# Graph stage of a GNN and expert-FFN kernel: kept blocks come by plain DMA and are turned by TensorE instead of by a DMA transpose

### What does this kernel compute?

```python
# 6250 nodes with 256 features; 106250 edges: 50000 pairs in both directions and a loop on each node
src = concatenate([_s, _d, loop]); dst = concatenate([_d, _s, loop])      # then sorted by dst
def _L0_gnn_ref(verts, edges, w0_w, w0_b, w1_w, w1_b):
    verts_w0 = verts @ w0_w.T + w0_b            # 256 wide
    verts_w1 = verts @ w1_w.T + w1_b            # 128 wide
    src = concatenate([edges[:, 1], edges[:, 0]]); dst = concatenate([edges[:, 0], edges[:, 1]])
    neighbor_sums = segment_sum(verts_w1[src], dst, num_segments=6250)
    return verts_w0 + pad(neighbor_sums, 128 more columns)
x = x + _L0_gnn_ref(_layernorm(x), stack([src, dst], axis=1), ...)
x = x + _L0_ffn_ref(_layernorm(x), ...)   # gelu layer of 1024, softmax gate of 8, the argmax expert's product
```

### What does the change do?

The DMA transpose goes. The same rows of `kept` are fetched by a plain DMA into `fetched` (three buffers), PE turns them tile by tile into a half of `win_ps`, and ACT copies that to `turned` (two buffers in place of four). Each fetched block is one more numbered item of `win_ps`; it is turned two blocks ahead of its use. A block now has six pieces instead of five.

```diff
-FETCHED = 4
+FETCHED = 3
+TURNED = 2
+LEAD = 2
-PIECES = 5
+PIECES = 6
+FETCH_PIECE = 3
+def turned_by(piece):
+    c, which = piece // PIECES, piece % PIECES
+    ahead = [("fetched", n) for n in range(LEAD)] if piece == 0 else []
+    if which == 0:
+        return ahead + [("block", c)]
+    return [("fetched", c + LEAD)] if which == FETCH_PIECE and c + LEAD < len(BLOCKS) else []
...
-        turned = sb("turned", [P, FETCHED, BLOCK, BN], f16)
+        fetched = sb("fetched", [P, FETCHED, CT, BLOCK, P], f16)
+        turned = sb("turned", [P, TURNED, BLOCK, BN], f16)
@@ SP
                         if c >= FETCHED:
-                            sp.wait_ge(added, c - FETCHED + 1)
+                            sp.wait_ge(item_ok, ITEMS["fetched", c - FETCHED] + 1)
...
-                        sp.dma_start_transpose(turned[:, c % FETCHED, 0:n, 0:wide],
-                                               kept[band * BN:band * BN + wide, t * P:(t + n) * P]).then_inc(turned_in[c % FETCHED], 16)
+                        sp.dma_start(fetched[:, c % FETCHED, 0:tiles_in(band), 0:n, :].rearrange("p k t l -> p k (t l)"),
+                                     kept[band * BN:band * BN + wide, t * P:(t + n) * P].rearrange("(k p) n -> p k n", p=P)
+                                     ).then_inc(fetched_in[c % FETCHED], 16)
@@ DVE, add(c)
-                        dve.wait_ge(turned_in[c % FETCHED], (c // FETCHED + 1) * 16)
+                        dve.wait_ge(item_read, ITEMS["fetched", c] + 1)
                         v = counts[:, band % 2, t:t + n, 0:wide]
-                        nc.vector.tensor_tensor(v, v, turned[:, c % FETCHED, 0:n, 0:wide], ALU.add).then_inc(added, 1)
+                        nc.vector.tensor_tensor(v, v, turned[:, c % TURNED, 0:n, 0:wide], ALU.add).then_inc(added, 1)
@@ ACT
+                    def read_fetched(c):
+                        band, t, n = BLOCKS[c]
+                        wide, at = tiles_in(band) * P, ITEMS["fetched", c]
+                        act.wait_ge(item_ok, at + 1)
+                        if c >= TURNED:
+                            act.wait_ge(added, c - TURNED + 1)
+                        nc.scalar.copy(turned[:, c % TURNED, 0:n, 0:wide],
+                                       halves(at)[:, 0:BLOCK * BN].rearrange("p (t n) -> p t n", t=BLOCK)[:, 0:n, 0:wide]
+                                       ).then_inc(item_read, 1)
@@ PE
+                    def turn_fetched(c):
+                        band, t, n = BLOCKS[c]
+                        at = ITEMS["fetched", c]
+                        pe.wait_ge(fetched_in[c % FETCHED], (c // FETCHED + 1) * 16)
+                        free(at)
+                        to = halves(at)[:, 0:BLOCK * BN].rearrange("p (t n) -> p t n", t=BLOCK)
+                        for u in range(n):
+                            for k in range(tiles_in(band)):
+                                last = nc.tensor.transpose(to[:, u, k * P:(k + 1) * P], fetched[:, c % FETCHED, k, u, :], ident_h[:, :])
+                        last.then_inc(item_ok, 1)
...
@@ PE, block_part(c, which)
-                            if which == 0:
-                                turn_block(c)
-                            if which in (1, 3) and c >= LAG_BACK:
-                                to_sources(c - LAG_BACK, which // 3)
+                            for what, n in turned_by(c * PIECES + which):
+                                if what == "block":
+                                    turn_block(n)
+                                else:
+                                    turn_fetched(n)
+                            if which in (1, 4) and c >= LAG_BACK:
+                                to_sources(c - LAG_BACK, which // 4)
...
-                            if which == 4 and count > half:
+                            if which == 5 and count > half:
```

More of the change, by code:

```diff
@@ L103, in number_items @@
     for band in range(-1, BANDS):
-        c, to = (BLOCKS_TO[band], BLOCKS_TO[band + 1]) if band >= 0 else (0, 0)
+        piece, to = (PIECES * BLOCKS_TO[band], PIECES * BLOCKS_TO[band + 1]) if band >= 0 else (0, 0)
         n = quads_in(band + 1) if band + 1 < BANDS else 0
@@ L114, in number_items @@
                 item("diagonal", band)
[L115 to L120, removed]
+            while band >= 0 and piece - PIECES * BLOCKS_TO[band] < pieces_upto(band, i):
+                for what in turned_by(piece):
+                    item(*what)
+                piece += 1
+        while piece < to:
+            for what in turned_by(piece):
+                item(*what)
+            piece += 1
     return numbers
@@ L600, in graph @@
         edge_in = [sem(f"edge_in{s}") for s in range(RING)]
-        turned_in = [sem(f"turned_in{s}") for s in range(FETCHED)]
+        fetched_in = [sem(f"fetched_in{s}") for s in range(FETCHED)]
         kept_out = [sem("kept_out0"), sem("kept_out1")]
@@ L607, in graph @@
         end_own, count_ok, total_ok, more_ok = sem("end_own"), sem("count_ok"), sem("total_ok"), sem("more_ok")
-        used = [*turned_in, *kept_out, code_own, code_ok, hot_ok, item_ok, item_read,
+        used = [*fetched_in, *kept_out, code_own, code_ok, hot_ok, item_ok, item_read,
                 added, diag_added, src_ok, src_added, dst_ok, dst_added, end_own, count_ok, total_ok, more_ok]
@@ L799, in read_block, with read_turned @@
                                        ).then_inc(item_read, 1)
+                    def read_fetched(c):
[7 more added lines that the diff above has]
+                                       ).then_inc(item_read, 1)
+                    def read_turned(piece):
+                        for what, c in turned_by(piece):
+                            if what == "block":
+                                read_block(c)
+                            else:
+                                read_fetched(c)
                     def read_diagonal(band):
@@ L829, in _ @@
                                 read_diagonal(band)
[L830 to L835, removed]
+                            while band >= 0 and piece - PIECES * BLOCKS_TO[band] < pieces_upto(band, i):
+                                read_turned(piece)
+                                piece += 1
+                        while piece < to:
+                            read_turned(piece)
+                            piece += 1
                         if n:
```

### What does the profiler show before the change?

One profiled execution on the slowest core, in us unless ns is written; L12 is line 12 of the kernel. 1 busy time (PEld: TensorE's weight loads), 2 busy tenths in 40 slices (PEclk: granted clock), 3 DMA queues, 4 the chain that ended last, 5 costly groups with the idle time before them and its releaser, 6 DMA issues. The chain is left out here.

```text
span 1279.1 us, 19183 instructions
## 1 busy us (share of the span) xinstructions
PE 1120.2 (88%) x7080; PEld 766.5 (60%) x7080; DVE 790.8 (62%) x1414; ACT 653.6 (51%) x800; POOL 192.0 (15%) x185
## 2 busy tenths in 40 slices
PE   5893668888889999999995999999993599999995
PEld 3562345555566666666654455555552588888884
DVE  5986999999888888787656444343326633333331
ACT  3462999888787777777642454545442011111110
POOL 3456010100000000000000000000000244444421
PEclk9996999999999999999998999999996799999998
DMA  9233597676555555445523356554232275555510
GB/s 278 76 116 99 156 281 200 159 195 159 137 136 101 133 127 118 103 91 106 102 46 113 128 187 204 190 190 173 109 131 83 81 296 190 178 174 174 179 70 14
DMA packets 253177, 184.94 MB, mean 145 GB/s; under 512 B 154131, under 2 KB 236820, under 8 KB 252960
## 3 DMA queue, kind: packets, MB, share of 16 engines
q1 hardware_dynamic: 192160, 98.40, 28.6%
q0 software_dynamic: 11984, 46.72, 10.8%
q10 hardware_dynamic: 48944, 38.60, 9.9%
HBM read 64.82 MB, written 82.84 MB: 115 GB/s over the span
## 5 line engine op out<-in xcount | busy, mean ns | idle before, releaser
L783 ACT CAST counts<-win_ps 128x980 f16<-128x980 f32 (+1 forms) x311 | 294.7, 979 | 79.7 <-PE win_ps L864 76.8
L864 PE MATMUL win_ps<-col_hot,src_hot 128*128 128x245 f16 x1258 | 193.7, 278 | 37.6 <-ACT counts L783 25.4
L1553 PE MATMUL down<-wd,HT 128*128 x896 | 203.8, 381 | 0.0
L681 DVE TENSOR_TENSOR col_hot<-cols,codes 128x1960 f16<-128x1960 f16 x164 | 192.7, 1175 | 0.0
L1392 PE MATMUL r_up<-r_xT,w 128*128 128x512 f32 (+1 forms) x416 | 185.9, 572 | 0.0
L1553 PEld LDWEIGHTS down<-wd,HT 128*128 128x128 f32 x896 | 167.1, 192 | 20.5
L875 PE MATMUL dst_ps<-counts,v1p 128*128 128x384 f16 (+1 forms) x914 | 176.5, 316 | 0.6 <-DVE counts L696 0.6
L864 PEld LDWEIGHTS win_ps<-col_hot,src_hot 128*128 128x128 f16 x1258 | 113.9, 99 | 105.1 <-issue 28.1
L1530 ACT COPY HT<-e_tps 128x512 f32<-128x512 f32 x56 | 32.8, 585 | 253.9 <-PE e_tps L1541 253.9
L797 ACT COPY turned_back<-win_ps 128x1536 f16<-128x1536 f16 (+3 forms) x108 | 137.7, 1275 | 45.1 <-PE win_ps L891 43.3
L915 PE MATMUL src_ps<-turned_back,v1p 128*128 128x512 f16 (+3 forms) x600 | 156.7, 366 | 0.7 <-DVE sumT L705 0.6
(11 more groups left out here) (196 smaller groups left out, 1167.2 us busy)
## 6 DMA issues: line engine op xcount, KB each, us to landing
rows<-r_work SPq DMA_DIRECT2D x24, 1024.0 KB, 4.0
wd<-in_Wd SPq DMA_DIRECT2D x8, 1024.0 KB, 7.2
X<-in_x SPq DMA_DIRECT2D x12, 512.0 KB, 8.9
residual<-X SPq DMA_DIRECT2D x12, 512.0 KB, 2.9
rows<-r_work SPq DMA_DIRECT2D x9, 512.0 KB, 3.4
kept<-counts ACTq DMA_DIRECT2D x1, 4416.0 KB, 15.4
kept<-counts ACTq DMA_DIRECT2D x1, 4128.0 KB, 15.9
r_work<-residual SPq DMA_DIRECT2D x8, 512.0 KB, 5.0
```

Source lines behind the costliest of these rows:

```text
L681: nc.vector.tensor_tensor(col_hot[:, s, :, :, :], cols[:, :, :].unsqueeze(1).to_broadcast([P, BATCH // PAIR, WCOL, PAIR]), each(1, WCOL), ...
L783: last = nc.scalar.copy(counts[:, band % 2, :, at:at + full * WIN].rearrange("p h (w r) -> p h w r", r=WIN), win_ps[:, n % 2, 0:full, 0:WC ...
L864: last = nc.tensor.matmul(win_ps[:, n % 2, w, 0:WCOL], src_hot[:, b % HOTS, pair, :, half], col_hot[:, b % HOTS, pair, :, half], start=Tru ...
L1553: last = nc.tensor.matmul(down[:, n % 3, 0:D], HT[:, n % 3, j, :], wd[:, j, ds(e * D, D)], start=(j == 0), stop=(j == KH - 1))
```

### What were the times without the change?

| | before |
|---|---|
| median of 3 runs | 1281.62 us (1279.94 to 1282.54) |
| profiled execution's own time | 1280.89 us |
| its span in the profile | 1279.1 us |
| PE busy | 1120.2 us (88%) |
| DVE busy | 790.8 us (62%) |
| ACT busy | 653.6 us (51%) |
| mean granted TensorE clock | 0.962 |
| `turned<-kept` DMA transposes | 108, issued from 154.6 to 680.1 us, median 3.8 us to landing |

### Faster or slower?

New time over old: 1.0788, so slower.

The changed kernel takes 1381.82 us (median of 4 runs, 1380.97 to 1382.25) against 1280.78 us for the kernel before in the same session: a ratio of 1.0788, 95% interval 1.0769 to 1.0807. The forecast was 1354 us, with a range of 1336 to 1376.

What follows compares the result with a forecast made beforehand. PE, DVE and ACT were taken as nearly full from about 155 to 690 us, PE alone bounding from 420 to 660. Terms of 3, 17, 47 and 7 us, together about 73, gave 1354 us, range 1336 to 1376.

Steps and rivals of the forecast that it cites:

- The sum: Graph stage, about 155 to 690 us: new PE and ACT work spread like the existing block work adds about 73 us.
- Nobody waited for the DMA transposes, so next to nothing is gained: Whole run: DVE idles 0.7 us before additions that ended on the transposes' landing, so removing 108 gains next to nothing.
- The way to a faster kernel: the DMA transposes slow memory or the engines: Rival: without small-packet transposes, quads, additions and products shorten by more than the added work; about 1265 us; chance faster 0.03.
- The new work is 80.5 us of TensorE and 137.7 us of ScalarE: Second turn of the blocks: 1128 more PE transposes take 80.5 us, 108 more ACT copies 137.7 us.
- From 160 to 240 us ScalarE's new copies cost about 3 us: From 160 to 240 us: ACT comes to 80.0 us of work, about 3 us more time.
- From 240 to 420 us the busy times are summed and divided by a filling of 97%: 17 us: From 240 to 420 us: ACT reaches 190.7 us, PE 184.2; at 97% filling 197 us, 17 more.
- From 420 us on TensorE alone bounds and has 45 us more to do, and the last band costs 7: 54 us: From 420 to 660 us: PE reaches 276.1 us, at 96% filling 287, 47 more; last band's chain about 7 more.

### Why was the prediction right in its direction and too small?

A band is here the time from one store of `kept` to the next. Band 1 is the one from 158.4 to 179.8 us in the kernel before, bands 4 to 9 run there from 228.3 to 414.8 us and bands 10 to 14 from there to 625.0 us.

**The main cause.** A fetched block that TensorE turns has to pass through one of the two halves of `win_ps`, the PSUM tile that quads, turned blocks and diagonals already share in one order, and ScalarE has to empty that half before the next user of it can start. This handing over costs time even when there is next to no work in it. Of the 101 us, 41 are the bulk of this work, 43 the extra handovers and 17 the rest, in the order in which they were taken away. With all but one transpose of each fetched block and all but 64 elements per lane of each copy left out (from the eleventh block on), the kernel still took 1341.3 us, 40.5 less than the changed kernel's 1381.8. With no turn, no copy and no place in `win_ps` at all for these blocks it took 1298.1 us, another 43.2 less. The remaining 17 us, to the 1280.8 us of the kernel before, are about 16 us in band 1, most of it one stall, and 8 us in bands 2 to 4, less the 7 us by which bands 5 to 14 are shorter in that run than before. That run differs there from the kernel before in the order of the pieces, in one fetch buffer fewer and in the kind of DMA.

**The steps that failed.** The sum put the stretch from 160 to 240 us at 3 us, and bands 1 to 3 grew by 22. It put the stretch from 240 to 420 us at 17 us, and bands 4 to 9 grew by 28. It put the rest at 54 us, and 52 were measured. So it had the wait of TensorE for a fetch at nothing, and it had the middle filled to 97% with no price for handing over a half of `win_ps`.

**Nobody waited for the DMA transposes, so next to nothing is gained. Right.** The kernel before, with its transposing fetches replaced by plain ones and nothing else new, took 1279.0 us, a ratio of 0.9991 (0.9981 to 1.0001). The median time to land was 3.8 us transposing and 3.4 us plain. The Trainium skill says on the page Advanced Engine Details and Errata, section X-Bar Transpose (TRN2), that "TRN2 transpose DMAs are as fast as regular DMAs"; in these two medians the plain one is a tenth shorter, and in the kernel's time the two can't be told apart.

**The way to a faster kernel: the DMA transposes slow memory or the engines. It did not happen.** The same run excludes it to within 2.4 us: bands 5 to 14 took 371.1 us with either kind of fetch, and VectorE's additions kept their length (0.95 us).

**The new work is 80.5 us of TensorE and 137.7 us of ScalarE. Right in size.** The trace after shows 81.0 and 137.7 us. How much of it counts was another matter. On top of the kernel with one transpose and 64 copied elements for each of these blocks, the full copies alone cost 17.6 us (1358.9 against 1341.3), the full turns alone 32.6 (1373.8), and both 40.5. The rest fell into time in which the engine was idle: in bands 5 to 14 the full turns made TensorE's busy time 40.7 us longer and the stretch 24.5, the full copies made ScalarE's busy time 81.1 us longer and the stretch 16.3.

**From 160 to 240 us ScalarE's new copies cost about 3 us. Wrong, and the largest miss.** Bands 1 to 3 grew by 22 us, and 17 of them stand in band 1, which has one block: it grew from 21.4 to 38.5 us. The change turns two blocks ahead, and the second of them belongs to band 2 and needs rows of the store that was issued at 157.0 us and took 15.1 us to land. The fetch went out at 172.2 us and TensorE waited 12.3 us for it, with every engine behind it. It restarted at a granted clock of 0.50, the 1.2 GHz level, for some 8 us. Before the change only VectorE waited on a fetch, and it needed this one a band later. The prediction had read that nobody waited for a fetch and kept that for the new kernel, without asking which instruction would now stand behind it. With that turn and the next one moved to the end of block 0's pieces the kernel took 1373.1 us, 8.7 less, and band 1 26.9 us. A shorter wait of 2.45 us, for VectorE's addition, which now follows a turn and a copy, stood in its place, and the clock was 0.57 for the 8 us behind it; how much of the 5.5 us that were left in band 1 this explains was not tried.

**From 240 to 420 us the busy times are summed and divided by a filling of 97%: 17 us. The step that failed in the middle.** Bands 4 to 9 grew by 28 us (186.5 to 214.9). The 97% stands in no row: ScalarE, which was to set the time there, was busy 149.5 of 180 us before, 83%, and VectorE and TensorE 89%. In the changed kernel ScalarE came to 163.5 of 180 us, 91%; with that filling the same sum gives about 30 us. Most of the cost is the handing over of the two halves, which the sum left out. With a lone transpose and a small copy for each fetched block, bands 4 to 9 took 204.9 us, and without any item for these blocks 183.6. Over bands 5 to 14 the 75 items cost 40.6 us in that comparison, 0.54 us each. TensorE was idle for 0.34 of it, above all before quads that needed a half that ScalarE had not emptied.

**From 420 us on TensorE alone bounds and has 45 us more to do, and the last band costs 7: 54 us. Close in total, in part by luck.** From band 10 to the end of the span 52 us were measured (41.8 in bands 10 to 14, 10.5 in the rest), and TensorE was busy 226.7 of 240 us, 94%, not far from the 96% of the sum. But the turns are not all of it. With a lone transpose and a small copy for each fetched block, bands 10 to 14 still took 229.1 us, against 210.2 before and 208.8 without items, so about half of their growth is there with hardly any turning. The full turns then fill part of the waits: in bands 5 to 14 TensorE was idle for 44.8 us with lone transposes and for 28.6 with all of them, with small copies in both. The sum put bands 10 to 14 at 47 us, all for the turns. There the turns cost 20.5 us over lone transposes (249.6 less 229.1, with small copies) and the handovers 20.3 (229.1 less 208.8), so a term counted too high and one left out nearly cancel.

**What is left open.** Whether another order of the items, or a third part of `win_ps`, would take most of the 43 us away was not tried, and neither was what the six pieces and the three fetch buffers are each worth. The 41 and the 43 us hold for the order in which work and items were taken away; the items were not taken away with the work left in.

### What carries over to other kernels?

Price a new step that passes through a shared ring of buffers by its handovers as well as by its busy time: with two halves between TensorE, busy 93% of the time in bands 5 to 14 before the change, and ScalarE, busy 78%, an all but empty item cost 0.54 us. A wait that costs nothing on one engine says nothing about the same transfer once another engine, which takes its work in order, has to wait for it; for each turn or load that is moved ahead, look up when its data can be there at the earliest. And before a DMA transpose is replaced to relieve the DMA, let the plain fetch run alone in the old kernel: here that one run would have shown that no more than 2.4 us of 1281 were to be had.

### What did the runs show of the hardware that was not expected?

- A wait of 12.3 us was followed by about 8 us at a granted TensorE clock of 0.50. With the early turn moved, a wait of 2.45 us at the same place of the program was followed by 8 us at 0.57; TensorE had been busy 4.35 of the 6.5 us before it. The kernel before had 1.00 there, with TensorE busy 14.7 of 21.4 us and no wait of it over 0.7 us. The Trainium skill, on the page TensorE: Matmul & The Clock Gate, section HAM oscillation — how this bites in real kernels, describes a matmul kernel whose waits for a DMA leave TensorE to start each tile at the lower clock. Both runs show such a fall, the second after a wait for another engine and not for a DMA.
- A lone 128x128 transpose is listed with 0.22 us, but the product behind it started 0.05 us after it. So the busy times of TensorE's lines overlap and add up to more than the engine's: from 253.9 to 625.0 us of the kernel before they come to 430.5 us, and the engine's busy time is 345.2. The price of the lone transpose lies in what stands behind it: 0.79 us from its start when that was a quad that needed the other PSUM half.
- Replacing 154,131 packets under 512 B in the whole kernel by 9,556 (the kernel before with a plain fetch) left the time within 0.2%, and TensorE's busy time in bands 5 to 14 was 345.2 us with either.
